# Start-up loads reordered, first norms kept in PSUM beside heads 1 and 2, and one head's sum moved from GpSimd to VectorE, in a fused convolution-attention and top-2 expert kernel

**Trace summary.** The page is one execution under the profiler, slowest core; times in us unless marked ns, Lnnn a source line. Parts: engine busy times, 40 slices in busy tenths (PEclk is TensorE's granted clock), DMA queues, the critical chain, the costliest instruction groups (busy, mean ns, idle before and its releaser), DMA issues.

```text
span 161.8 us, 2708 instructions
## 1 busy us (share of the span) xinstructions
PE 127.0 (79%) x671; PEld 90.5 (56%) x672; DVE 100.9 (62%) x279; ACT 72.9 (45%) x167; POOL 102.6 (63%) x103
## 2 busy tenths in 40 slices
PE   4469958999999999802979999999999999970000
PEld 1164624655755755502447888888988888850000
DVE  0774799699999999879933543544434444220372
ACT  2718319895465130059412464555556555550000
POOL 7953775999999999500387377777777763452000
PEclk9955996899999999965569999999999999998555
DMA  3949956155745700007033222333334341012994
GB/s 103 288 84 323 353 163 219 34 115 169 232 131 166 235 0 4 0 21 240 0 97 97 69 95 88 112 97 97 97 99 117 88 117 66 32 65 81 260 342 160
DMA packets 17752, 20.86 MB, mean 129 GB/s; under 512 B 2288, under 2 KB 16144, under 8 KB 17744
## 3 DMA queue, kind: packets, MB, share of 16 engines
q1 hardware_dynamic: 14112, 13.37, 27.2%
q0 software_dynamic: 2400, 6.56, 13.6%
q10 hardware_dynamic: 1232, 0.84, 1.6%
HBM read 15.62 MB, written 5.14 MB: 128 GB/s over the span
## 4 chain that ended last, share of the span: by engine, by line
PE 64%; DVE 16%; DMA 5%; POOL 5%; issue 4%; ACT 3%; SPq 1%; POOLq 0%; DVEq 0%
PE x_banks L1098 7%; PE x_banks L1099 7%; PE x_banks L1100 7%; PE Z L970 6%; PE Z L972 5%; PE Z L971 5%; DMA oT<-choice_rows 3%; PE Z L1098 3%; PE Z L1100 3%; PE Z L1133 3%; PE Z L1099 3%; PE x_banks L1112 3%; PE x_banks L937 3%; DVE terms L633 3%; PE x_banks L1003 2%
## 5 line engine op out<-in xcount | busy, mean ns | idle before, releaser
L454 POOL DMA_INDIRECT terms<-xn_rows,src_tok x23 | 22.9, 996 | 19.3 <-DVE src_tok L636 12.3
L472 POOL DMA_INDIRECT choice_rows<-terms,dst_row x23 | 22.6, 985 | 14.6 <-ACT terms L605 9.7
L426 POOL TENSOR_TENSOR w_lo<-w_raw,w_hi 128x1536 fp32r<-128x1536 f32 x8 | 27.6, 3448 | 3.0 <-ACT w_hi L520 3.0
L633 DVE TENSOR_TENSOR terms<-Z,qx 128x640 f32<-128x640 f32 (+1 forms) x32 | 20.5, 686 | 5.1 <-PE Z L972 4.9
L305 POOL TENSOR_TENSOR kv<-kx 128x640 f32<-128x640 f32 x15 | 18.5, 1247 | 5.7 <-PE Z L972 3.6
L633 DVE TENSOR_TENSOR C<-x_banks,C 128x256 f32<-128x256 f32 x23 | 9.8, 425 | 19.3 <-ACT C L591 19.3
L1098 PE MATMUL x_banks<-w_hi,xh 128*128 x46 | 20.0, 434 | 0.7 <-DVE xl L633 0.7
L633 DVE TENSOR_TENSOR xl<-x_banks,xh 128x256 fp32r<-128x256 f32 x23 | 9.7, 424 | 14.4 <-ACT xh L585 14.4
L1100 PE MATMUL x_banks<-w_hi,xl 128*128 x46 | 18.2, 396 | 0.0
L1099 PE MATMUL x_banks<-w_lo,xh 128*128 x46 | 18.1, 395 | 0.0
L591 ACT ACTIVATE C<-x_banks 128x256 f32<-128x256 f32 x23 | 8.8, 384 | 19.8 <-PE x_banks L1100 19.8
(11 more groups left out here) (158 smaller groups left out, 253.8 us busy)
## 6 DMA issues: line engine op xcount, KB each, us to landing
toep<-kpad SPq DMA_DIRECT2D x16, 128.0 KB, 4.3
w_raw<-in_L_ffn_Wg SPq DMA_DIRECT2D x8, 256.0 KB, 4.2
w_raw<-in_L_ffn_Wu SPq DMA_DIRECT2D x8, 256.0 KB, 4.3
w_raw<-in_L_ffn_Wd SPq DMA_DIRECT2D x8, 256.0 KB, 4.9
xn_rows<-Q SPq DMA_DIRECT2D x4, 256.0 KB, 2.1
C<-choice_rows SPq DMA_DIRECT2D x4, 256.0 KB, 4.7
oT<-choice_rows SPq DMA_DIRECT2D x4, 256.0 KB, 5.3
C<-in_ctx SPq DMA_DIRECT2D x6, 128.0 KB, 4.4
```

The source lines that it names most:

```text
L426: nc.gpsimd.tensor_tensor(w_lo[:, e, :], w_raw[:, s, :], w_hi_f[:, e, :], ALU.subtract).then_inc(s_lo, 1)
L454: pool.indirect_dma_start(rows[:, k % 4, :], None, xn_d, bass.IndirectOffsetOnAxis(ap=src_tok[:, k:k + 1], axis=0)).then_inc(s_gath[k % 4] ...
L472: pool.indirect_dma_start(y_d, bass.IndirectOffsetOnAxis(ap=dst_row[:, n:n + 1], axis=0), ys[:, n % 4, :], None).then_inc(s_scat[n % 4], 16)
L633: return nc.vector.tensor_tensor(dst, a, b, op)
```

**Starting point.**

| stretch, us | PE | DVE | ACT | POOL | clock | what runs |
|---|---|---|---|---|---|---|
| 0 to 8 | 3.37 | 3.21 | 3.72 | 6.92 | 1.00 | loads, constants, norm of tiles 0 and 1 |
| 8 to 16 | 6.66 | 4.78 | 3.89 | 3.68 | 0.59, 0.56 | transposes, first convolution |
| 16 to 24 | 6.50 | 6.61 | 2.19 | 5.85 | 1.00 | heads 0 and 1, second norm |
| 24 to 32 | 7.29 | 7.01 | 7.33 | 5.90 | 0.72, 0.85 | heads 2 to 4 |
| 32 to 56 | 23.37 | 23.13 | 14.17 | 24.00 | 1.00 | heads 4 to 12 |
| 56 to 68 | 11.27 | 11.67 | 1.47 | 10.68 | 1.00 | heads 13 to 15 |
| 68 to 84 | 8.80 | 11.85 | 7.92 | 3.75 | 0.77, 0.50, 0.50, 0.52 | routing, first gathers |
| 84 to 162 | 59.77 | 32.60 | 32.21 | 41.82 | 1.00 until 120 | expert blocks, output |

**Reference program.**

```python
def _L0_xattn_ref(k, v, q, ssm_kernel, D, head_dim):
    B, HD, L = k.shape
    H = HD // head_dim
    fft_size = 2 * L
    ...
    kv = jnp.einsum('bhil,bhjl->bijhl', k_, v_)
    kv_f = jnp.fft.rfft(kv, n=fft_size)
    kernel_f = jnp.fft.rfft(ssm_kernel, n=fft_size)
    y = jnp.fft.irfft(kv_f * kernel_f, n=fft_size)[..., :L]
    out = y + kv * D[None, None, None, :, None]
    out = jnp.einsum('bijhl,bhil->bjhl', out, q_)
    out = jnp.transpose(out, (0, 2, 1, 3)).reshape(B, H * head_dim, L)
    return out.astype(k.dtype)

def _L0_ffn_ref(x, Wr, Wg, Wu, Wd):
    ...
    probs = jax.nn.softmax(x @ Wr, axis=-1)
    topk_w, topk_idx = jax.lax.top_k(probs, K)
    topk_w = topk_w / jnp.sum(topk_w, axis=-1, keepdims=True)
    output = jnp.zeros_like(x)
    for i in range(E):
        sel = topk_idx == i
        w_i = jnp.sum(topk_w * sel.astype(x.dtype), axis=-1, keepdims=True)
        h = jax.nn.silu(x @ Wg[i]) * (x @ Wu[i])
        e_out = h @ Wd[i]
        output = output + w_i * e_out
    return output

x = x + _L0_xattn_ref(ctx, ctx, _layernorm(x, axis=-1), ssm_kernel, D, 8)
x = x + _L0_ffn_ref(_layernorm(x, axis=-1), Wr, Wg, Wu, Wd)
```

**Modification.** The filter and skip loads go first on SyncE's queue, the reversed filter copy goes from ScalarE to VectorE, and its store to DRAM is issued by SyncE ahead of x tiles 2 and 3. ScalarE issues x tiles 0 and 1 and the router weights; GpSimd issues x tiles 4 to 7 behind its constants. The small tiles of the first norm move from SBUF to PSUM, their steps are reordered, and the first query tiles are written by ScalarE. The statistics of tiles 4 to 7 move from before head 0 to beside head 1, the rest of that norm from head 1 to head 2. TensorE convolves heads 1 to 3 ahead of the first router product and the next query transposes. Head 14 is summed by VectorE; GpSimd's last split comes after its one sum. Before the first convolution five fillers run in two places instead of four in one (2, then 3), and the three behind the slot weights are gone.

```diff
--- before.py
+++ after.py
@@ -63,8 +63,8 @@
     RAW = [e % RAWS for e in range(E)]
     PAIR = [slice(2 * g, 2 * g + 2) for g in range(NG)]
     SNAP = 1.5 * 2 ** 30
-    POOL_SUMS = (13, 14)
-    CLOCK0, CLOCK_C, CLOCK3, CLOCK1, CLOCK2 = 6, 4, 4, 5, 3
+    POOL_SUMS = (13,)
+    CLOCK0, CLOCK_C, CLOCK3, CLOCK1 = 6, 3, 4, 5
     assert HD == P and G == 8 and LT == 2 and FT == 2 and B == 8 and E == 8 and NBLK == 23
 
     def tile_rows(dram, n):
@@ -127,8 +127,8 @@
         spare = sb("spare", [P, NBLK])
 
         stats = sb("stats", [P, B, 6])
-        mv = [sb(f"mv{i}", [P, B, 2]) for i in range(2)]
-        var = [sb(f"var{i}", [P, B]) for i in range(2)]
+        mv = sb("mv", [P, B, 2])
+        var = sb("var", [P, B])
         rstd = [sb(f"rstd{i}", [P, B]) for i in range(2)]
         std = sb("std", [P, B])
         newton = sb("newton", [P, B])
@@ -196,6 +196,9 @@
         o_route_ps = [[T[:, :, 0:E], T[:, :, E + L:2 * CW]] for T in X1_bank]
         q_route_ps = [T[:, :, 2 * CW:2 * CW + E] for T in X1_bank]
         iota_ps = TA[:, 0, 2 * CW + 2 * E:2 * CW + 3 * E]
+        norm_ps = TA[:, 1, 2 * CW + 2 * E:2 * CW + 2 * E + 5 * B]
+        mv_ps = norm_ps[:, 0:2 * B].rearrange("p (b s) -> p b s", s=2)
+        var_ps, root_ps, step_ps = (norm_ps[:, i * B:(i + 1) * B] for i in (2, 3, 4))
         rank_ps = TA[:, 0, 0:(B + 1) * E].rearrange("p (b e) -> p b e", e=E)
         index_ps = Z1[:, 0, 0:2 * NBLK].rearrange("p (n k) -> p n k", n=2)
         count_ps = Z1[:, 1, 3 * NBLK:5 * NBLK].rearrange("p (n k) -> p n k", n=2)
@@ -215,7 +218,6 @@
         s_wr = sem("s_wr")
         s_ident = sem("s_ident")
         s_const = sem("s_const")
-        s_q = sem("s_q")
         s_tr = sem("s_tr")
         s_kT = sem("s_kT")
         s_qx = sem("s_qx")
@@ -246,6 +248,7 @@
         s_back = sem("s_back")
         s_xn = sem("s_xn")
         s_qshift = sem("s_qshift")
+        s_std = sem("s_std")
         s_qa = sem("s_qa")
         s_xnd = [sem(f"s_xnd{i}") for i in range(NG)]
         s_member = sem("s_member")
@@ -347,12 +350,17 @@
             def load_toep(h):
                 sp.dma_start(toep[:, h % 4, :], toeplitz[:, h, :]).then_inc(s_toep[h % 4], 16)
 
-            load_tiles(X, x, s_x, 0)
+            sp.dma_start(flt[:], ssm).then_inc(s_flt, 16)
+            sp.dma_start(skip_sb[:], skip.rearrange("(h a) -> h a", a=1)).then_inc(s_flt, 16)
+            load_tiles(C, ctx, s_ctx, 0)
+            sp.wait_ge(s_kpz, 1)
+            sp.wait_ge(s_kpa, 2)
+            sp.dma_start(kpad_d, kpad).then_inc(s_kpd, 16)
             load_tiles(X, x, s_x, 1)
-            load_tiles(C, ctx, s_ctx, 1)
             sp.wait_ge(s_kpd, 16)
             load_toep(0)
             load_toep(1)
+            load_tiles(C, ctx, s_ctx, 1)
             load_raw(sp, slice(0, 1), RAW[0])
             load_toep(2)
             load_toep(3)
@@ -394,9 +402,6 @@
                                     pattern=[[1, P]], channel_multiplier=1).then_inc(s_ident, 1)
             nc.gpsimd.memset(ones[:], 1.0).then_inc(s_const, 1)
             nc.gpsimd.memset(minus_mean[:], -1.0 / L).then_inc(s_const, 1)
-            for g in (2, 3):
-                for n in (2 * g, 2 * g + 1):
-                    pool.dma_start(X[:, n, :], tile_rows(x, n)).then_inc(s_x[g], 16)
 
             nc.gpsimd.memset(none[:], 0.0).then_inc(s_const, 1)
 
@@ -419,6 +424,10 @@
             nc.gpsimd.tensor_scalar(tri[:], tri[:], 0.0, None, ALU.is_gt).then_inc(s_const, 1)
             nc.gpsimd.tensor_scalar(iota_bp[:], iota_bp[:], SNAP, None, ALU.add).then_inc(s_const, 1)
 
+            for g in (2, 3):
+                for n in (2 * g, 2 * g + 1):
+                    pool.dma_start(X[:, n, :], tile_rows(x, n)).then_inc(s_x[g], 16)
+
             w_hi_f = w_hi[:].bitcast(F32)
 
             def split_lo(e, s):
@@ -436,8 +445,6 @@
                 products(nc.gpsimd, h, h % 4).then_inc(s_kv, 1)
                 if h in split_after:
                     split_lo(split_after[h], RAW[split_after[h]])
-            for e in range(len(split_after), E):
-                split_lo(e, RAW[e])
             for n, h in enumerate(POOL_SUMS):
                 pool.wait_ge(s_qkv, h + 1)
                 dst, _ = summands(h)
@@ -448,6 +455,8 @@
                 pool.wait_ge(s_half, 2 * n + 2)
                 t = summands(h)[1]
                 nc.gpsimd.tensor_tensor(dst, t[:, :, :, :, 0], t[:, :, :, :, 1], ALU.add).then_inc(s_psum, 1)
+            for e in range(len(split_after), E):
+                split_lo(e, RAW[e])
 
 
             def gather(k):
@@ -475,16 +484,8 @@
 
         @block.scalar
         def _(act):
-            act.dma_start(flt[:], ssm).then_inc(s_flt, 16)
-            act.dma_start(skip_sb[:], skip.rearrange("(h a) -> h a", a=1)).then_inc(s_flt, 16)
             for n in range(2):
-                act.dma_start(C[:, n, :], tile_rows(ctx, n)).then_inc(s_ctx[0], 16)
-            act.wait_ge(s_flt, 2 * 16)
-            nc.scalar.copy(kpad[:, 0:L - 1], flt[:, :0:-1]).then_inc(s_kpr, 1)
-            act.wait_ge(s_kpr, 1)
-            act.wait_ge(s_kpz, 1)
-            act.wait_ge(s_kpa, 1)
-            act.dma_start(kpad_d, kpad).then_inc(s_kpd, 16)
+                act.dma_start(X[:, n, :], tile_rows(x, n)).then_inc(s_x[0], 16)
             act.dma_start(wr_sb[:], w_route.rearrange("(t p) e -> p t e", p=P)).then_inc(s_wr, 16)
             act.wait_ge(s_warm, 1)
             nc.scalar.activation(warm[:, 1:2], warm[:, 0:1], ACT.Sqrt)
@@ -493,7 +494,8 @@
 
             def take_root(n):
                 act.wait_ge(s_var, n + 1)
-                nc.scalar.activation(root[:, roots[n]], var[n // 2 and 1][:, roots[n]], ACT.Sqrt).then_inc(s_root, 1)
+                to, of = (root_ps, var_ps) if n < 2 else (root, var)
+                nc.scalar.activation(to[:, roots[n]], of[:, roots[n]], ACT.Sqrt).then_inc(s_root, 1)
 
             def evacuate_k(g):
                 act.wait_ge(s_ctr, g + 1)
@@ -525,7 +527,7 @@
                     wrap_products(nc.scalar.copy, h % 4).then_inc(s_dup, 1)
 
             def query(tiles):
-                act.wait_ge(s_qshift, 1)
+                act.wait_ge(s_qshift, 2 if tiles.start else 1)
                 for b in range(tiles.start, tiles.stop):
                     q, from_x = (a[:, b, :].rearrange("p (t l) -> p t l", t=LT) for a in (Q, X))
                     nc.scalar.activation(q[:, :, ::-1], from_x, ACT.Identity, bias=shift[:, b:b + 1],
@@ -533,12 +535,13 @@
 
             take_root(0)
             evacuate_k(0)
+            query(PAIR[0])
             evacuate_q(0)
+            wrap(1, 2)
             evacuate_k(1)
-            wrap(1, 2)
-            take_root(1)
             wrap(3)
             split_hi(0)
+            take_root(1)
             wrap(4)
             query(PAIR[1])
             split_hi(1)
@@ -640,62 +643,64 @@
                     last = nc.vector.bn_stats(stats[:, b, :], X[:, b, :])
                 return mark(last)
 
-            def aggregate(tiles, n):
+            def aggregate(tiles):
                 for b in range(tiles.start, tiles.stop):
-                    last = nc.vector.bn_aggr(mv[n][:, b, :], stats[:, b, :])
+                    last = nc.vector.bn_aggr(mv[:, b, :], stats[:, b, :])
                 return mark(last)
 
-            def variance(tiles, n):
-                nc.vector.tensor_scalar(var[n][:, tiles], mv[n][:, tiles, 1], EPS, None, ALU.add).then_inc(s_var, 1)
-
-            def reciprocal_root(tiles, n, root_n):
+            def variance(tiles):
+                nc.vector.tensor_scalar(var[:, tiles], mv[:, tiles, 1], EPS, None, ALU.add).then_inc(s_var, 1)
+
+            def reciprocal_root(tiles, root_n):
 
                 dve.wait_ge(s_root, root_n + 1)
-                yield mark(nc.vector.reciprocal(rstd[n][:, tiles], root[:, tiles]))
-                yield mark(tt(newton[:, tiles], rstd[n][:, tiles], rstd[n][:, tiles], ALU.mult))
-                yield mark(nc.vector.scalar_tensor_tensor(newton[:, tiles], newton[:, tiles], -0.5, var[n][:, tiles],
+                yield mark(nc.vector.reciprocal(rstd[1][:, tiles], root[:, tiles]))
+                yield mark(tt(newton[:, tiles], rstd[1][:, tiles], rstd[1][:, tiles], ALU.mult))
+                yield mark(nc.vector.scalar_tensor_tensor(newton[:, tiles], newton[:, tiles], -0.5, var[:, tiles],
                                                           ALU.mult, ALU.mult))
-                yield mark(nc.vector.scalar_tensor_tensor(rstd[n][:, tiles], newton[:, tiles], 1.5,
-                                                          rstd[n][:, tiles], ALU.add, ALU.mult))
+                yield mark(nc.vector.scalar_tensor_tensor(rstd[1][:, tiles], newton[:, tiles], 1.5,
+                                                          rstd[1][:, tiles], ALU.add, ALU.mult))
 
             def shifts(tiles):
-                nc.vector.scalar_tensor_tensor(shift[:, tiles], mv[1][:, tiles, 0], -1.0, rstd[1][:, tiles], ALU.mult,
```

(90 more changed lines are left out.)

**Outcome.** The kernel now needs 3.2% less time.

The kernel after took 158.35 us (median of 4 runs, 156.65 to 159.23), that before 162.97 us beside it (median of 4, 162.28 to 165.15). The ratio is 0.9683 with a 95% interval of 0.959 to 0.9775: 4.6 us or 3.2% faster. The profiled execution took 159.23 us, the longest of the four, with a span of 157.4 us. Medians here are of all executions, while the ratios leave out those that took over 1.5% more than the fastest of the same kernel, this one among them.

A forecast was written before the change was run, and what follows sets the result against it. TensorE, VectorE and GpSimd were taken as nearly full in the heads, so time could be won only ahead of about 32 us and behind the heads: -1.2 - 2.0 + 1.2 - 1.0 = -3.0 us, about 160.0 us, range 157.9 to 162.6.

The forecast's parts named there:

- the two causes that count: Ahead of about 32 us: earlier store of the padded filter, -1.2 us; norm steps in PSUM, net -2.0 us.
- two smaller terms: Behind the middle heads: VectorE's sum of head 14, +1.2 us; the three fillers gone ahead of gathered rows' transposes, -1.0 us.
- The start: Ahead of head 0: filter store issued from SyncE at about 3.6 us, not 4.82, ends the first convolution some 1.2 us earlier.
- The norm in PSUM: Two six-column VectorE steps beside GpSimd, 3.29 and 1.18 us, fall to about 0.2 each in PSUM, taking out 4.1 us.
- The statistics, aggregation and variance that move beside head 1: Behind head 0 on VectorE: four statistics cost 1.4 us, aggregation and variance some 0.7, set against the norm's 4.1 us.
- Head 14's sum: At the end of the heads: VectorE sums head 14 too, 1.22 us on the path, counted as +1.2.
- The fillers: Ahead of the first transposes of gathered rows: three fillers of 1.47 us gone, counted as 1.0 us won.
- The way to a slower time: Half clock in heads 0 to 2, low in first expert blocks: 2 us lost each, 166.2 us; over 2% slower: 0.05.
- GpSimd's last split: At the end of the heads: it should end about when VectorE does, so costs nothing.

**Why the prediction was wrong in its size.**

The prediction named the two causes that count and summed them with two smaller terms to -3.0 us, 160.0 us, range 157.9 to 162.6, with half its chance on a change within 2%. The kernel took 158.35 us, 4.6 us or 3.2% less than before, near the fast end of that range; a repetition took 157.04, below it. **The main cause is two things together: VectorE's small norm steps moved from SBUF to PSUM, and the store of the padded filter, from which the convolution's Toeplitz tile is loaded, went ahead of most of the x and ctx loads. With both undone the kernel took 164.85 us, 1.0078 of the kernel before; with the norm alone back in SBUF 161.68 us (159.87 to 165.44); with the loads alone back 162.61 us.** With only GpSimd's four loads back ahead of the store, the first convolution started at 10.38 us, against 12.66 with SyncE's four back as well and 9.53 to 10.76 in four traces with neither; so SyncE's order should make the larger part, which wasn't tried alone.

- **The start, put at -1.2 us, was -2.8 us in one trace and -4.3 in another: this step failed.** (The start is the time up to VectorE's product of head 0's convolution with the query, called query product here.) It priced only an earlier issue of the filter's store, from 4.82 to 3.6 us. The store was issued at 4.59 and 3.88 us, but it landed 1.5 and 1.7 us after its issue instead of 4.2, so the Toeplitz tile was issued 2.8 and 3.4 us earlier than the 8.98 us of before. Nor was that tile what held the first convolution before: it had landed at about 12.3 us, while TensorE went without a wait from the router products at 9.34 us through eight transposes and four fillers (matmuls whose result nobody reads) at 12.35 to the convolution at 14.06, at a granted clock of 0.50 from 10 to 14 us, which made it longer. That list of TensorE is the gate which the prediction missed. In the first trace of the kernel after, the router products run at 6.06 us and the query transposes at 8.10, four transposes stand behind the first convolution, and TensorE waits 2.01 us for the Toeplitz tile until 10.76 us. In the second the list ran at the lengths of half clock and was the gate again, at 10.06. With the old order of the loads on the new queues TensorE waits for the tile until 12.66 us. So the order of the loads makes 1.9 to 2.6 us of the 3.3 to 4.0 us at the first convolution, and the earlier and shorter list of TensorE the other 1.4. What opens the list is read from the traces and wasn't tried alone: the router weights, issued at 5.18 us before, landed at about 9.28, just ahead of the first router product at 9.34; they are now issued at 2.15 and land at about 4.9.
- **The norm in PSUM was named and its mechanism was right.** It expected 4.1 us out of two steps, and the steps went from 3.29 and 1.18 to 0.17 us each. With the norm's small tiles back in SBUF and all orders kept, these two steps took 1.79 and 1.18 us, a third 0.96, and each ended within 0.03 us of a GpSimd instruction; from head 0's query product to head 3's it then took 12.47 us instead of 9.03. With the loads undone too, PSUM was worth less there: 10.98 us without it and 9.19 with it. The Trainium skill, in SBUF — State Buffer, section "SBUF: two separate sides", says that a VectorE operation with two SBUF inputs and a GpSimd operation that reads SBUF share a port pair, and that the one which starts first keeps it for its whole instruction. The trace agrees for the two steps with two inputs, with ends that coincide within 0.03 us. The third step has one tensor as its input and was held all the same.
- **The statistics, aggregation and variance that move beside head 1 were charged at 2.1 us, and this was too much: net -2.0 us was predicted from head 0 to head 3, and -3.05 measured (12.07 to 9.02).** After the change head 1's query product starts at 17.73 us, while the convolution that it needs ends at about 17.6; VectorE would have waited for it without the statistics too, so they were nearly free. This is read from the trace and wasn't tried alone. The kernel before also lost 0.70 us at head 3 to a convolution at half clock, which is gone.
- **Head 14's sum, put at +1.2 us, cost 1.13 and 1.14 us.** This term was right: VectorE's two last sums take 2.34 us, and the rest of the heads is 39.33 us long instead of 38.20.
- **The fillers, put at -1.0 us, were mis-sized.** The first expert product comes 0.7 to 0.8 us earlier relative to the gather indices than before the change, but only 0.4 us earlier than with the three fillers put back, since TensorE then waits 1.47 us for the second gather. And the clock was at half in the first expert blocks in four of six traces without them and in neither of the two with them; where it was, the experts took 59.20 to 60.29 us instead of 57.64. With the fillers back the kernel took 157.73 us, without them 158.35 and, in a repetition, 157.04: no gain that can be measured.
- **The way to a slower time, half clock at the first heads and in the first expert blocks, happened in part.** The first profile after shows 0.58 in 12 to 16 us and half clock from about 80.2 to 83.6 us. It costs about 1.2 us at the first convolution (3.70 us until the query product, against 2.52 at full clock in the traces with the norm in SBUF and with GpSimd's loads back) and 1.6 us in the experts, too little to turn the result. The path had it that no fillers stand in the gap ahead of the first convolution; four stand ahead of the query transposes, and none in the gap of 2.01 us itself.
- GpSimd's last split, expected to cost nothing, ran from 58.65 to 62.10 us, ahead of VectorE's last sum at 62.76, and cost nothing.

With the stages as the first trace has them, the sum is -2.76 - 3.05 + 1.13 - 0.78 = -5.46 us. Longer experts took 1.43 of this back and 0.37 were won behind them, which gives the 4.4 us between the spans. So two gains were put too low, and the low clock in the experts, which the sum had at nothing, hid a part of that.

**What to carry to other kernels.**

A VectorE step of a few columns that takes over a microsecond beside GpSimd may be a wait in disguise: compare its end with the ends of GpSimd's instructions, and try its operands in PSUM if they coincide. Before pricing an earlier load, find out whether its consumer waits for it at all; here TensorE's own list was the gate, and the load became the gate only once that list started earlier. Price the landing too, and not only the issue: the store's landing fell from 4.2 to 1.5 us after its issue. Work put into time in which the engine would wait anyway costs nothing, so charge it only beyond the wait. And take low clock out of a comparison before its causes are priced: the piece from the first convolution to the query product took 2.52 us at full clock and up to 4.81 us below it.

**What was unexpected of the hardware.**

- A one-input copy of 16 x 255 elements on VectorE took 0.28 us in one execution and 0.89 in another of the same kernel; it started at 3.44 us in one, and at 3.55 us, 0.02 us behind GpSimd's 0.77 us iota, in the other. A start later by a tenth of a microsecond became 0.7 us for the store behind it.
- Moving 512 KB from behind a small store to ahead of it changed the store's landing from 1.7 to 3.2 us after its issue and that of the load behind it from 3.9 to 3.1 us; the load landed at 10.3 instead of 9.5 us.
- The experts, 57.64 us at full clock, took 59.20 and 60.29 us where the granted clock was at half until about 83.6 us and until some way into 84 to 85 us, with the same instructions of the experts in the same order.
- In one trace TensorE's instructions took the lengths of half clock from 5.5 to about 11 us (four transposes 1.06 us against 0.66, three fillers 1.44 against 0.81), while the profile gives the granted clock as 1.00 in 4 to 12 us. The length of equal instructions showed what the clock's row did not.
